# Sharing out the low halves of the scaled activations between GpSimd and VectorE, with another instruction order

## The chip, the cores and the metric

The kernel runs on the 8 cores of one Trainium2 chip. Each core takes 8 of the 64 graphs and holds all the weights; the cores exchange nothing. The metric is the device time in microseconds of the slowest core. The profile is that of core 2, the slowest of the eight in the profiled execution.

## The reference, cut to what matters

Four layers, each a graph part and a mixture of experts, each added to `x` of shape (64, 128, 128):

```
x = x + attention(layernorm(x));     x = x + experts_0(layernorm(x))   # 8 experts, hidden 512, relu
x = x + conv_and_lstms(layernorm(x)); x = x + experts_1(layernorm(x))  # 8 experts, hidden 128, gelu
x = x + edge_attention(layernorm(x)); x = x + experts_2(layernorm(x))  # 16 experts, hidden 256, relu
x = x + hops(layernorm(x));          x = x + experts_3(layernorm(x))   # 8 experts, hidden 256, gelu
```

Experts are weighted by the top two of a softmax over their gates. The LSTM part runs four LSTMs of 1, 2, 3 and 4 steps one after the other.

## The kernel before

The 8 graphs of a core are two groups of four (512 columns each). Everything runs transposed, with 128 partitions of features and 512 columns of tokens, and each group has work tiles, PSUM banks and semaphores of its own, so that one group's graph part can run beside the other's mixture.

All experts are computed for all tokens. A mixture is cut into units of 128 hidden features: 32 in layer 0, 8 in layer 1, 32 in layer 2, 16 in layer 3, so 88 for each group and 176 in all. For near-fp32 precision every operand of these products is split into a high half (rounded to fp32r) and a low half (the rest), and a product is three matmuls: high by high, low by high, high by low. A unit `k` goes through these steps, each a class of its own:

- `Up` (TensorE, L917 to L919): three matmuls of tokens by first weights into one of two PSUM banks.
- `Hid` (ScalarE, L972): bias and activation, from PSUM into one of `NS` = 5 work tiles.
- `Spread` (TensorE, L946): once for each expert, its routing weight spread over all partitions in PSUM.
- `Scale` (VectorE, L990): activation times routing weight.
- `High` (ScalarE, L1006): the high half of the scaled activation.
- `Low` (L1023): scaled activation minus high half. `is_pooled` sends it to GpSimd where the unit's number modulo 8, counted through all of the group's layers, is in `POOLED`, and to VectorE where not. Each engine counts its own lows on its own semaphore, and `lows` turns a unit into that count.
- `Down` (TensorE, L1069 to L1071): three matmuls of the halves by second weights, summed over all units in one PSUM bank. It waits for the unit's low half.

`Tail` turns the sum back and adds it to `x`. Beside this, `Split` cuts weights into halves (ScalarE high at L460; low on VectorE and GpSimd in turn at L469, and the LSTM weights' low on VectorE at L471), `EdgeTables`, `OutputBiases`, `LayerOneTables` and `HopParts` prepare tables, and `Norm` (L507 to L539) goes through VectorE, GpSimd and ScalarE.

No engine chooses what to run next: `merged` writes one order for all engines before launch. It repeatedly takes, of all rows of work whose next tick has its needs planned, the one with the smallest rank. The rank is the planned start (from the costs that each class gives, such as 1.25 for a low on GpSimd and 0.6 on VectorE, and 0.4 for each hand-over) plus the class's entry in `YIELD`. `DELAY` holds back a row's first tick, `GAP` spaces a row's ticks. Each engine then issues its instructions in that order and waits on semaphores, so an instruction that isn't ready holds up all that stand behind it on its engine. The two graph rows of layer 0 start from `setup`, whose own delay thus moves the origin of the whole plan.

Of the kernel before, what the change touches and what calls it, by code (L numbers as in the profile page):

```python
# [47 lines left out]
class Layer:  # L48


    def __init__(self, n, experts, tiles, act, weighting, residual):
        self.n, self.E, self.HT, self.act, self.weighting, self.residual = n, experts, tiles, act, weighting, residual
        self.K = experts * tiles
# [769 lines left out]
class Mixture:  # L823


    NS, UPS = 5, 2
    POOLED = (1, 3, 5, 7)

    def __init__(self, chip, routing, split, former):
        self.former, self.side = former, routing.side  # L830
# [24 lines left out]
    def lows(self, u, pooled):  # L855

        mine = [i for i in range(8) if (i in self.POOLED) == pooled]
        return u // 8 * len(mine) + sum(i < u % 8 for i in mine)

    def is_pooled(self, u):  # L860
        return u % 8 in self.POOLED

# [1085 lines left out]
def ticks_of(*stages):  # L1948

    return [(stage, t) for stage in stages for t in range(stage.ticks)]  # L1950
# [4 lines left out]

YIELD = {"biases.OutputBiases": 1.09, "chain00.Attention": -0.129, "chain00.Norm": -1.105,
# [23 lines left out]
DELAY = {"chain01": 33.22, "chain10": 16.52, "chain11": 0.91, "chain20": 0.08, "chain30": 3.85, "chain31": 0.01,  # L1982
         "mix00": 66.05, "mix01": 93.27, "mix10": 22.98, "mix11": 179.95, "mix20": 190.43, "mix21": 160.29,
         "mix30": 28.88, "setup": 40.65, "layer_one": 16.5, "tables": 0.55, "split0": 37.55, "biases": 52.35,
         "split1": 12.22, "hop_parts": 42.19, "split2": 8.46, "split3": 79.04}
GAP = {"tables": 9.49, "split1": 2.87, "split2": 1.38, "split3": 3.23}


class Row:


    def __init__(self, name, stages, after=None):
        self.name, self.ticks, self.delay, self.gap = name, ticks_of(*stages), DELAY.get(name, 0.0), GAP.get(name, 0.0)
        self.after = [after] if isinstance(after, tuple) else list(after or ())
# [3 lines left out]
def merged(rows):  # L1998
# [7 lines left out]
    while True:  # L2006
        best = None
        rows = [row for row in rows if row.at < len(row.ticks)]
        for row in rows:
# [4 lines left out]
            if all(tick in ended for tick in needs):  # L2014
                ready = max([row.clock] + [ended[tick] + (row.delay if row.at == 0 and tick in row.after else 0.0) for tick in needs])
                start = min([max(ready, free[engine]) for engine, _ in stage.costs(t) if engine.isupper()], default=ready)
                rank = start + YIELD.get(f"{row.name}.{type(stage).__name__}", 0.0)
                if best is None or rank < best[0]:
# [209 lines left out]
```

## Time and profile before

| | us |
|---|---|
| median of 3 runs | 513.24 (512.97 to 515.61) |
| profiled execution | 513.02 |
| its span, core 2 (slowest) | 511.3 |
| spans of the 8 cores | 505.7 to 511.3 |
| TensorE matmul busy | 442.0 (86%) |
| VectorE busy | 350.9 (69%) |
| ScalarE busy | 350.0 (68%) |
| GpSimd busy | 189.3 (37%) |

The profiled execution lies 0.2 us under the median, and 1.7 us of it are outside the span. "Busy" is the time in which an engine had an instruction in work; a matmul of 512 columns is shown with 0.39 to 0.40 us, while two follow each other every 0.23 us, since they are pipelined. Roughly, 0 to 50 us are loads, attention and tables, 50 to 155 us the mixture of layer 0 (for both groups), 155 to 245 us convolutions and LSTMs, 245 to 300 us the mixture of layer 1, from about 300 us the edge attention and then, from 330 to 440 us, the mixture of layer 2, and after that hops and the mixture of layer 3.

### The profile page before, as it was taken

What the parts mean: (1) busy time and instruction counts of PE and PEld (TensorE: products, weight loads), DVE (VectorE), ACT (ScalarE), POOL (GpSimd) and SP (SyncE); (2) the same over time, 40 slices, a digit from 0 to 9 for tenths busy, and PEclk for the clock granted to TensorE, in tenths of its full rate; (3) what the DMA queues carried; (4) which work ended last, traced back from release to release, by engine and by line L of the source; (5) the groups of instructions that cost most, each with busy time, mean ns of one, the idle gap of its engine ahead of it and who ended that gap; (6) DMA issues with size and microseconds to landing.
All of it is one profiled execution on the core that took longest, in us unless ns stands there. A gap on an engine that the chain in (4) does not pass through costs nothing.

```text
span 511.3 us, 8660 instructions; the slowest of 8 cores (505.7 to 511.3 us)
## 1 busy us (share of the span) xinstructions
PE 442.0 (86%) x2041; PEld 347.5 (68%) x2041; DVE 350.9 (69%) x881; ACT 350.0 (68%) x693; POOL 189.3 (37%) x188
## 2 busy tenths in 40 slices
PE   2748899999998787884889877999999999999996
PEld 2536686767876667773656755787888788667775
DVE  1786998987874456666576542677867857786774
ACT  2546899787894576653576824669787869866974
POOL 2553535264553001202124512056445545245243
PEclk9956999999998999885599996899999999999899
DMA  8950000000004600000400000000000000000001
GB/s 215 329 189 3 0 2 1 1 1 1 0 2 124 206 1 1 2 0 1 167 0 2 0 2 0 2 0 3 1 0 2 1 2 3 0 1 1 2 0 42
DMA packets 2929, 16.72 MB, mean 33 GB/s; under 512 B 321, under 2 KB 449, under 8 KB 1218
## 3 DMA queue, kind: packets, MB, share of 16 engines
q1 hardware_dynamic: 2882, 16.18, 9.8%
q8 instruction: 19, 0.31, 0.3%
q14 instruction: 28, 0.23, 0.2%
HBM read 15.65 MB, written 0.52 MB: 32 GB/s over the span
## 4 chain that ended last, share of the span: by engine, by line
PE 64%; DVE 12%; ACT 10%; issue 9%; POOL 2%; DMA 1%; DVEq 0%; POOLq 0%; ACTq 0%; SPq 0%
PE group_psum L917 7%; PE group_psum L919 7%; PE group_psum L918 7%; PE group_psum L1069 6%; PE group_psum L1070 6%; PE group_psum L1071 6%; PE group_psum L946 4%; PE group_psum L556 2%; PE group_psum L1306 2%; DVE group_work L990 2%; PE group_psum L1326 2%; DVE group_hid_low L1023 1%; ACT group_hid_high L1006 1%; ACT big_high L460 1%; PE group_psum L712 1%
## 5 line engine op out<-in xcount | busy, mean ns | idle before, releaser
L1023 POOL TENSOR_TENSOR group_hid_low<-group_work,group_hid_high 128x512 fp32r<-128x512 f32 x88 | 121.7, 1385 | 151.9 <-ACT group_hid_high L1006 151.8
L972 ACT ACTIVATE group_work<-group_psum,constants 128x512 f32<-128x512 f32 x176 | 117.7, 684 | 27.9 <-PE group_psum L1071 14.2
L990 DVE TENSOR_TENSOR group_work<-group_work,group_psum 128x512 f32<-128x512 f32 x176 | 116.0, 683 | 29.9 <-PE group_psum L946 16.4
L1006 ACT ACTIVATE group_hid_high<-group_work 128x512 fp32r<-128x512 f32 x176 | 106.0, 626 | 26.8 <-DVE group_work L990 25.6
L1023 DVE TENSOR_TENSOR group_hid_low<-group_work,group_hid_high 128x512 fp32r<-128x512 f32 x88 | 66.6, 758 | 21.0 <-ACT group_hid_high L1006 19.9
L917 PE MATMUL group_psum<-tokens_high,big_high 128*128 128x512 f32 x128 | 55.0, 429 | 1.2 <-ACT group_work L972 1.1
L1069 PE MATMUL group_psum<-group_hid_high,big_high 128*128 128x512 f32 x128 | 52.6, 411 | 3.5 <-DVE group_hid_low L1023 1.8
L918 PE MATMUL group_psum<-tokens_low,big_high 128*128 128x512 f32 x128 | 51.9, 405 | 0.0
L919 PE MATMUL group_psum<-tokens_high,big_low 128*128 128x512 f32 x128 | 51.8, 405 | 0.0
L1070 PE MATMUL group_psum<-group_hid_low,big_high 128*128 128x512 f32 x128 | 50.5, 394 | 0.0
L1071 PE MATMUL group_psum<-group_hid_high,big_low 128*128 128x512 f32 x128 | 50.3, 393 | 0.0
L469 POOL TENSOR_TENSOR big_low<-big_raw,big_high 128x512 fp32r<-128x512 f32 x16 | 22.3, 1402 | 65.3 <-ACT big_high L460 65.3
L946 PE MATMUL group_psum<-group_own_weights,selector 128*128 128x512 f32 x80 | 33.4, 420 | 4.3 <-DVE group_work L990 2.2
L523 ACT ACTIVATE group_work<-x_all,group_shift,group_rstd 128x128 f32<-128x128 f32 x64 | 26.3, 482 | 14.1 <-POOL group_shift L539 14.1
L1069 PEld LDWEIGHTS group_psum<-group_hid_high,big_high 128*128 128x128 f32 x128 | 24.1, 188 | 13.1 <-issue 8.2
L917 PEld LDWEIGHTS group_psum<-tokens_high,big_high 128*128 128x128 f32 x128 | 24.9, 195 | 9.1 <-issue 3.9
L919 PEld LDWEIGHTS group_psum<-tokens_high,big_low 128*128 128x128 f32 x128 | 24.9, 194 | 6.2
L918 PEld LDWEIGHTS group_psum<-tokens_low,big_high 128*128 128x128 f32 x128 | 25.0, 195 | 5.1 <-issue 0.2
L1071 PEld LDWEIGHTS group_psum<-group_hid_high,big_low 128*128 128x128 f32 x128 | 24.1, 188 | 5.6
L1070 PEld LDWEIGHTS group_psum<-group_hid_low,big_high 128*128 128x128 f32 x128 | 24.1, 188 | 5.1 <-issue 0.5
L556 PE MATMUL group_psum<-constants,group_work 128*128 128x128 f32 x72 | 17.7, 350 | 9.9 <-DVE group_work L1475 6.4
L946 PEld LDWEIGHTS group_psum<-group_own_weights,selector 128*128 128x128 f32 x80 | 15.0, 188 | 14.2 <-issue 11.4
(282 smaller groups left out, 884.7 us busy)
## 6 DMA issues: line engine op xcount, KB each, us to landing
big_raw<-in_experts SPq DMA_DIRECT2D x8, 1024.0 KB, 13.7
mid_raw<-in_lstm SPq DMA_DIRECT2D x2, 1024.0 KB, 22.5
mid_raw<-in_experts SPq DMA_DIRECT2D x2, 1024.0 KB, 7.9
small_raw<-in_experts SPq DMA_DIRECT2D x1, 1024.0 KB, 26.2
constants<-in_constants SPq DMA_DIRECT2D x1, 972.5 KB, 7.7
x_all<-in_x SPq DMA_DIRECT2D x2, 256.0 KB, 5.8
out<-x_all SPq DMA_DIRECT2D x2, 256.0 KB, 2.1
constants<-in_constants SPq DMA_DIRECT2D x1, 359.0 KB, 5.8
```

The source lines that it names most:

```text
L556: mm = pe.transpose(tile_of(fill.psum, b), tile_of(source, b), chip.const("ident"))
L917: pe.matmul(bank, w.high[:, mix.first(k)], high_x, start=True, stop=False)
L918: pe.matmul(bank, w.high[:, mix.first(k)], low_x, start=False, stop=False)
L919: pe.matmul(bank, w.low[:, mix.first(k)], high_x, start=False, stop=True).then_inc(mix.up_ready, 1)
L946: pe.matmul(mix.side.spread[:, :], chip.selector[:, e:e + 1].to_broadcast([P, P]), chip.own_weights[mix.g][:, :], start=True, stop=True).t ...
L972: act.activation(mix.hidden(k), mix.side.up[k % mix.UPS][:, :], mix.layer.act, bias=self.chip.const(f"b1_{mix.layer.n}")[:, k:k + 1]).then ...
L990: dve.tensor_tensor(mix.hidden(k), mix.hidden(k), mix.side.spread[:, :], ALU.mult).then_inc(mix.scaled_ready, 1)
L1006: act.activation(mix.halves(k)[0], mix.hidden(k), ACT.Copy).then_inc(mix.high_ready, 1)
L1023: return engine.tensor_tensor(low, mix.hidden(k), high.bitcast(F32), ALU.subtract)
L1069: pe.matmul(bank, w.high[:, mix.second(k)], high, start=False, stop=False)
L1070: pe.matmul(bank, w.high[:, mix.second(k)], low, start=False, stop=False)
L1071: pe.matmul(bank, w.low[:, mix.second(k)], high, start=False, stop=(k == mix.K - 1)).then_inc(mix.down_ready, 1)
```

## The change

`POOLED` loses an entry and moves another: GpSimd makes the low halves of units 1, 4 and 7 of each eight in place of 1, 3, 5 and 7; VectorE makes the others. The waits of `Down` and the counts of `lows` follow by themselves. `YIELD`, `DELAY` and `GAP` have other numbers, so that `merged` writes another order for all engines. No operation is added or removed. The diff, with the entries of the tables that the text speaks of:

```
-    POOLED = (1, 3, 5, 7)
+    POOLED = (1, 4, 7)
...
-         "chain10.AddHidden": -1.07, ... "chain11.AddHidden": -7.426,
+         "chain10.AddHidden": -0.896, ... "chain11.AddHidden": -4.146,
...
-         "hop_parts.HopParts": 7.73,
+         "hop_parts.HopParts": 27.844,
...
-         "mix10.Hid": -1.162, ... "mix10.Low": -0.135, "mix10.Scale": -13.516,
+         "mix10.Hid": -4.765, ... "mix10.Low": -1.087, "mix10.Scale": -11.309,
...
-         "mix11.Low": 1.268, ... "mix30.Low": -12.298, ... "mix31.Low": -12.197,
+         "mix11.Low": -7.587, ... "mix30.Low": -4.997, ... "mix31.Low": -6.177,
...
-         "setup.Setup": -27.375,
+         "setup.Setup": -31.746,
...
-DELAY: "setup": 40.65, "split0": 37.55, "biases": 52.35, "hop_parts": 42.19, "split2": 8.46, "split3": 79.04
+DELAY: "setup": 62.94, "split0": 43.83, "biases": 53.75, "hop_parts": 68.5, "split2": 13.83, "split3": 73.23
...
-GAP = {"tables": 9.49, "split1": 2.87, "split2": 1.38, "split3": 3.23}
+GAP = {"tables": 12.02, "split0": 0.31, "split1": 1.92, "split2": 1.05, "split3": 2.88}
```

## Rows read from the trace of the kernel before

**Rows 1.** The page: span, busy time by engine, 40 slices of PE and its clock.
```profile
span 511.3 us, 8660 instructions; the slowest of 8 cores (505.7 to 511.3 us)
...
PE 442.0 (86%) x2041; PEld 347.5 (68%) x2041; DVE 350.9 (69%) x881; ACT 350.0 (68%) x693; POOL 189.3 (37%) x188
...
PE   2748899999998787884889877999999999999996
...
PEclk9956999999998999885599996899999999999899
```

**Rows 2.** Windows by stage: us, busy of PE, PEld, DVE, ACT, POOL, clock, DMA, GB/s.
```profile
0.00:50.00 50.00, 28.99 (x99) 22.23 (x99) 31.51 (x106) 22.61 (x51) 20.37 (x31) 0.80 0.60 188
50.00:80.00 30.00, 28.11 (x127) 21.37 (x127) 25.55 (x43) 26.29 (x56) 12.79 (x12) 1.00 0.00 1
80.00:120.00 40.00, 36.89 (x160) 27.21 (x160) 37.31 (x85) 32.60 (x64) 20.29 (x17) 1.00 0.00 1
120.00:155.00 35.00, 34.89 (x154) 27.82 (x153) 26.84 (x48) 31.18 (x57) 19.90 (x17) 1.00 0.00 1
155.00:245.00 90.00, 66.31 (x387) 57.65 (x385) 51.40 (x141) 49.30 (x128) 11.28 (x15) 0.87 0.16 50
245.00:300.00 55.00, 47.52 (x208) 34.80 (x208) 33.05 (x107) 36.74 (x67) 18.89 (x18) 0.90 0.09 35
...
330.00:440.00 110.00, 109.72 (x514) 88.66 (x514) 82.94 (x194) 87.50 (x159) 54.41 (x47) 1.00 0.00 1
440.00:511.00 71.00, 64.79 (x282) 48.41 (x280) 48.81 (x113) 50.82 (x89) 28.32 (x26) 0.98 0.02 8
```

**Rows 3.** The page: the chain that ended last, by engine.
```profile
PE 64%; DVE 12%; ACT 10%; issue 9%; POOL 2%; DMA 1%; DVEq 0%; POOLq 0%; ACTq 0%; SPq 0%
```

**Rows 4.** The page's costliest groups: busy and mean of one, idle before and releaser.
```profile
L1023 POOL TENSOR_TENSOR group_hid_low<-group_work,group_hid_high 128x512 fp32r<-128x512 f32 x88 | 121.7, 1385 | 151.9 <-ACT group_hid_high L1006 151.8
...
L1023 DVE TENSOR_TENSOR group_hid_low<-group_work,group_hid_high 128x512 fp32r<-128x512 f32 x88 | 66.6, 758 | 21.0 <-ACT group_hid_high L1006 19.9
...
L918 PE MATMUL group_psum<-tokens_low,big_high 128*128 128x512 f32 x128 | 51.9, 405 | 0.0
```

**Rows 5.** The line L1023 in the whole trace: duration min/median/max in ns.
```profile
L1023 POOL TENSOR_TENSOR group_hid_low<-group_work,group_hid_high x88: 1267/1298/2236, 53.6 to 504.3; 128x512 fp32r<-128x512 f32 x88
L1023 DVE TENSOR_TENSOR group_hid_low<-group_work,group_hid_high x88: 654/691/1771, 53.9 to 503.6; 128x512 fp32r<-128x512 f32 x88
```

**Rows 6.** What PE waited for: us in total, times, longest.
```profile
PE group_psum L556 <- DVE group_work L1475: 6.4, 2, 4.0
...
PE group_psum L1069 <- DVE group_hid_low L1023: 2.0, 5, 0.7
...
PE group_psum L1069 <- POOL group_hid_low L1023: 1.8, 5, 0.6
```

**Rows 7.** Groups by line from 80 to 120 us, VectorE: busy, mean of one.
```profile
L1023 DVE TENSOR_TENSOR group_hid_low<-group_work,group_hid_high 128x512 fp32r<-128x512 f32 x12 | 11.1, 924 | 0.4 <-ACT group_hid_high L1006 0.2
L471 DVE SCALAR_TENSOR_TENSOR mid_low<-mid_raw,mid_high 128x128 fp32r<-128x128 f32 (+1 forms) x10 | 7.4, 775 | 0.0
```

**Rows 8.** The line L1023 from 80 to 120 us: duration min/median/max in ns.
```profile
L1023 DVE TENSOR_TENSOR group_hid_low<-group_work,group_hid_high x12: 682/688/1592, 81.5 to 120.0; 128x512 fp32r<-128x512 f32 x12
```

**Rows 9.** Instructions in order of time, VectorE and GpSimd: start, us, instruction.
```profile
93.76 1.51 DVE L1023 TENSOR_TENSOR group_hid_low<-group_work,group_hid_high 128x512 fp32r<-128x512 f32 x1
95.19 1.85 DVE L471 SCALAR_TENSOR_TENSOR mid_low<-mid_raw,mid_high 128x128 fp32r<-128x128 f32 x2
...
101.95 0.76 DVE L471 SCALAR_TENSOR_TENSOR mid_low<-mid_raw,mid_high 128x128 fp32r<-128x128 f32 x2
...
93.18 3.24 POOL L1023 TENSOR_TENSOR group_hid_low<-group_work,group_hid_high 128x512 fp32r<-128x512 f32 x2 [4.08 <-ACT group_hid_high L1006]
...
504.29 1.29 POOL L1023 TENSOR_TENSOR group_hid_low<-group_work,group_hid_high 128x512 fp32r<-128x512 f32 x1 [1.17 <-ACT group_hid_high L1006]
```

**Rows 10.** Instructions in order of time, PE after the LSTMs.
```profile
248.15 0.63 PE L918 MATMUL group_psum<-tokens_low,small_high 128*128 128x512 f32 x1
```

More of the change, by code:

```diff
@@ L1954 @@
 HOP = 0.4
-YIELD = {"biases.OutputBiases": 1.09, "chain00.Attention": -0.129, "chain00.Norm": -1.105,
[23 rows of a table removed]
[L1982 to L1985, printed above, removed]
-GAP = {"tables": 9.49, "split1": 2.87, "split2": 1.38, "split3": 3.23}
+YIELD = {"biases.OutputBiases": 1.403, "chain00.Attention": 0.173, "chain00.Norm": -0.785,
[23 rows of a table added]
+DELAY = {"chain00": 0.07, "chain01": 32.48, "chain10": 15.92, "chain11": 0.97, "chain21": 0.66, "chain30": 6.64,
[3 rows of a table added]
+GAP = {"tables": 12.02, "split0": 0.31, "split1": 1.92, "split2": 1.05, "split3": 2.88}
 class Row:
```

49 rows, old and new, of tables (DELAY, YIELD) are left out of this document.

## The prediction

> **What bounds the kernel now.** I first read the page's busy times and slices [rows 1]. TensorE is busy 442.0 of 511.3 us, and its slices stand at 8 or 9 tenths except at the start, around the LSTMs and at two seams; VectorE has 69%, GpSimd only 37%. Then the chain that ended last [rows 3]: 64% of it is TensorE, 12% VectorE, 2% GpSimd. Busy shares are averages over stages with different limits, so I cut the span into stages [rows 2]. The 511.3 - 442.0 = 69 us in which TensorE is idle lie almost all in a few of them: 21.0 us (50.00 - 28.99) before the mixture of layer 0, 23.7 us (90.00 - 66.31) under the LSTMs, 7.5 us (55.00 - 47.52) in the mixture of layer 1, 6.2 us in the last 71 us. From 330 to 440 us, in layer 2, it is idle for 0.3 us of 110. The mixture of layer 0, 50 to 155 us, has 1.9 + 3.1 + 0.1 = 5.1 us of idle TensorE, and there VectorE is the engine to watch: from 80 to 120 us it is busy 37.3 of 40 us, while TensorE is idle for 3.1.
>
> So where lows are made, TensorE is the bound nearly everywhere, and VectorE stands close behind it from 80 to 120 us. GpSimd is far from being the bound: it sat 151.8 us before its 88 lows, waiting for ScalarE's high half [rows 4]. What it has is latency: its low takes 1298 ns in the median, VectorE's 691 ns [rows 5]. TensorE waited for a low on GpSimd only 5 times, 1.8 us in all, and for one on VectorE 5 times, 2.0 us [rows 6].
>
> **What the diff moves.** Units 3 and 5 of each eight go from GpSimd to VectorE, unit 4 goes the other way. Each group has 88 units, eleven eights: for both groups 44 lows leave GpSimd and 22 come to it, net 22. GpSimd's lows lose 22 x 1.385 = 30.5 us of busy time [rows 4], and VectorE gains 22 x 0.691 = 15.2 us [rows 5]; its share goes from 69% to about 72%. By layers the net move is 8 (layer 0), 2 (layer 1), 8 (layer 2) and 4 (layer 3). The first unit of a mixture (0) stays on VectorE and the last (7) on GpSimd, so the kernel's very last low, 1.29 us on GpSimd at 504.29 [rows 9], isn't shortened: nothing is won at the end.
>
> **Term 1, the waits for lows: 0.** A low that leaves GpSimd is ready 1298 - 691 = 607 ns sooner if VectorE is free. Half of GpSimd's lows leave, which takes 0.9 of the 1.8 us [rows 6]; the 22 that come bring back 22/88 of it, 0.45; 22 more on VectorE add 22/88 of its 2.0 us, 0.5. That is 0.9 - 0.45 - 0.5, about nothing. The five tiles that a unit may be ahead by hide the rest; if that cover were gone, the two lines' whole 3.8 us would be at stake.
>
> **Term 2, VectorE in layer 0: +0.5 us (between 0 and +5.5).** From 80 to 120 us there are 24 lows, 12 on each engine [rows 7, 8]. Three of eight leave GpSimd 9, so VectorE gets 3 more: 3 x 0.69 = 2.1 us, where it has 2.7 us left. Queued behind such a low stand the scalings, the other group's tables and LSTM weights; TensorE waits for the scaling through its high half. But the rows show a relief. VectorE's lows take 924 ns in the mean there, though 688 in the median [rows 7, 8]. The slow ones stand beside GpSimd's: at 93.76 a low took 1.51 us and at 95.19 a pair of LSTM lows 1.85, while GpSimd worked on lows from 93.18 for 3.24 us; a pair without one beside it took 0.76 at 101.95 [rows 9]. The excess is 12 x (0.924 - 0.688) = 2.8 us on the lows and 7.4 - 5 x 0.76 = 3.6 us on the five pairs, 6.4 us for 12 lows of GpSimd, at most 0.53 each. Three fewer give back up to 1.6, so 2.1 - 1.6 = +0.5. With no relief and no slack, the eight moved lows of the whole stage cost 8 x 0.69 = 5.5; with slack outside 80 to 120 us (VectorE has 30.0 - 25.55 = 4.5 and 35.0 - 26.84 = 8.2 us left there [rows 2]) they cost nothing.
>
> What the row shows as slow VectorE lows beside GpSimd's is also a rule of the Trainium skill, in "SBUF — State Buffer", section "Who interferes with whom": a VectorE instruction with two SBUF inputs contends with a GpSimd instruction that reads SBUF. Against this change speaks "Perfetto Trace Analysis", section "Optimizing Scalar/DVE Operations": where VectorE is saturated, work may be handed to GpSimd, which would make term 2 the full +2.1; its next sentence, that the two share a read port so that this might not help, would make it +0.5, and the 924 ns are nearer to that.
>
> **Term 3, lows in layers 1, 2 and 3: 0.** From 330 to 440 us TensorE is idle for 0.3 us and VectorE busy for 82.9 of 110 [rows 2]; some 7 of the net moves add 4.8 us to it and leave 22 free. There is nothing to win, and nothing is lost while VectorE keeps up. The last 71 us have 22 us of VectorE free for the other moves.
>
> **Term 4, the new order: -1.9 us (between -6.4 and +6.4).** No row shows what another order costs. It can matter only where TensorE isn't already full: before 50 us, under the LSTMs, in layer 1 and at the end, 21.0 + 23.7 + 7.5 + 6.2 = 58 us of idle time [rows 2]. Much of the tables' change is one shift: setup's delay grows by 22.29, and with it the start of both graph rows, so most other delays only stand differently to that origin. What is left: the hop tables come later (they belong to layer 3 and cost GpSimd little), weight splits and biases come earlier against the chain, AddHidden of group 1 is less urgent, and the activations and lows of layer 1's mixtures (`mix10.Hid`, `mix11.Low`) are more urgent. The last falls into 245 to 300 us, where TensorE is idle for 7.5; I take a quarter of that. As ends I take the largest single wait behind the graph parts, 6.4 us in two waits for the LSTMs' sums [rows 6], gone altogether or there once more.
>
> **The sum.** Against the profiled execution's 513.0: 0 + 0.5 + 0 - 1.9 = -1.4, so 511.6. The profiled execution lies 0.2 under the median, so I forecast 511.8 us.
>
> **The rivals.**
> - A, the order closes the seam after the LSTMs. For: the 6.4 us there wait for group sums only [rows 6], and after them TensorE runs at half its clock, a matmul in 0.63 us at 248.15 [rows 10] against 0.405 in the mean over the kernel [rows 4]; the page's clock shows 5 tenths around it [rows 1]. A shorter pause there gives both. Against: an LSTM is a chain of small steps, which no order shortens. Time: 511.8 - 6.4 + 1.9, about 507.
> - B, relief from GpSimd counts on the path. The lows on VectorE lose 88 x (758 - 691) ns = 5.9 us over the kernel [rows 4, 5], the LSTM pairs 3.6. A quarter of the 9.5 goes, 2.4, and if the stage is bound by VectorE it shows in full in place of +0.5: 511.8 - 2.4 - 0.5, about 509. Against: outside layer 0 VectorE isn't the bound.
> - C, on the other side: VectorE becomes the bound of layer 0. It decides once its work from 80 to 120 us passes 40 us: 37.3 + 2.1 is 39.4 without relief, and an order that draws one more pair of LSTM lows (0.76) into the stretch passes it. Then each of the eight moved lows is paid, 5.5 us, and term 4 is used up: 513.2 + 5.5 - 1.9 to 513.2 + 5.5, 517 to 519.
> - D, the order opens a seam: one more pause of 6.4 us before a graph part: 513.2 + 6.4, about 519.5, or less if other seams close.
>
> That the change doesn't do what it says can be left out: the list alone decides which engine issues a low.
>
> **How the numbers follow.** A difference of about 0.5%, 2.6 us, is what a measurement of this kernel can tell from no change. Forecast (within 0.5%): 0.38. A 0.24 and B 0.14, both faster by more: 0.38 together. C 0.14 and D 0.10, slower by more: 0.24. The forecast's own range is 510.7 to 515.8. Eight in ten takes in A and B with a little more (a half-clock seam that closes gives more than the wait alone), so 505; and C and most of D, so 519.
>
> **What would show it.** GpSimd's L1023 with 66 instructions and VectorE's with 110; GpSimd's busy time some 30 us lower, VectorE's up by less than 15.2 (relief) or by all of it (none); VectorE's mean for L1023 under 758 ns. From 80 to 120 us: TensorE idle under 4 us if term 2 is right, over 6 for C. From 330 to 440 us no idle TensorE either way. Under the LSTMs and from 245 to 300 us, less idle time and fewer half-clock slices for A, more for D. I am wrong if the layer 0 mixture ends over 3 us later at the same start, or if the graph parts move by more than the 6.4 us.

## The result

The changed kernel takes 529.07 us in the median (528.22 to 530.45), the kernel before 513.11 (512.49 to 515.61): a ratio of 1.0317 with a 95% interval of 1.0294 to 1.0341. It is slower by 16 us, outside the range that was given. Some runs of a kernel had one die at a lower clock; ratios leave them out, and where a spread is wide below it is named. In the profiled executions the median of the eight cores' spans went from 509.8 to 522.6 us and the slowest core from 511.3 to 528.8, so some 13 us are lost on every core and the rest on the slowest one.

The page of the changed kernel, beside [rows 1]:

```profile
span 528.8 us, 8660 instructions; the slowest of 8 cores (521.8 to 528.8 us)
...
PE 450.5 (85%) x2041; PEld 351.1 (66%) x2041; DVE 370.7 (70%) x903; ACT 352.8 (67%) x693; POOL 159.8 (30%) x166
...
PE   2638998999996988775989877999999999979897
...
PEclk9976999999999798975589967799999999999999
```

VectorE has its 22 instructions more and GpSimd 22 fewer. VectorE's busy time grew by 370.7 - 350.9 = 19.8 us, more than the 15.2 forecast. TensorE runs the same 2041 matmuls, yet is busy for 450.5 - 442.0 = 8.5 us longer: it spent more time at its lower clock (between slices 13 and 26 there are more slices of 5 to 7 tenths; the core's mean granted clock is 0.914 where it was 0.930, which makes some 91 us of the span at 1.2 GHz in place of 72). And it is idle for 528.8 - 450.5 = 78.3 us, 9 more than the 69 before. The windows by stage, cut where this kernel's stages lie, beside [rows 2]:

```profile
50.00:160.00 110.00, 103.14 (x449) 77.95 (x449) 97.95 (x182) 92.84 (x178) 44.51 (x39) 1.00 0.00 1
160.00:250.00 90.00, 66.93 (x380) 58.35 (x379) 49.94 (x144) 49.02 (x127) 10.40 (x15) 0.83 0.17 55
250.00:310.00 60.00, 52.13 (x213) 39.95 (x214) 35.40 (x104) 37.54 (x67) 16.09 (x16) 0.81 0.07 25
...
340.00:455.00 115.00, 112.78 (x519) 88.09 (x519) 89.89 (x185) 89.38 (x159) 42.64 (x39) 1.00 0.00 1
455.00:528.00 73.00, 64.16 (x283) 47.20 (x282) 53.73 (x134) 51.01 (x90) 23.07 (x22) 0.99 0.02 8
```

By these windows no stage stands out: before 50 us TensorE is idle for 24.4 us where it was 21.0, in the mixture of layer 0 for 6.9 where it was 5.1, from 340 to 455 us for 2.2 where it was 0.3, at the end for 8.8 where it was 6.2, and the mixture of layer 1 stands at a clock of 0.81 where it had 0.90. But the windows of the two kernels hold different work at their borders; the stretches between fixed instructions, in the table further down, place the loss. The costliest groups, beside [rows 4], and what TensorE waited for, beside [rows 6]:

```profile
L1023 POOL TENSOR_TENSOR group_hid_low<-group_work,group_hid_high 128x512 fp32r<-128x512 f32 x66 | 88.7, 1343 | 185.2 <-ACT group_hid_high L1006 185.2
...
L1023 DVE TENSOR_TENSOR group_hid_low<-group_work,group_hid_high 128x512 fp32r<-128x512 f32 x110 | 85.0, 785 | 13.7 <-ACT group_hid_high L1006 13.2
```

```profile
PE group_psum L946 <- DVE group_work L990: 6.9, 14, 1.6
...
PE group_psum L1069 <- DVE group_hid_low L1023: 3.5, 7, 0.7
...
PE group_psum L1069 <- POOL group_hid_low L1023: 0.8, 1, 0.8
```

The waits for the lows themselves are 3.5 + 0.8 = 4.3 us against 3.8. What grew most is a wait that the prediction had no row for: L946, the spread of the next expert's weight, waits for VectorE's scalings of the expert before, 6.9 us in 14 times; in the kernel before the same wait was 2.2 us in 5.

### The profile page after: what moved, and what is told of

Its sections match the earlier page's. It is cut to its first block, busy times and chain, and to the rows that moved or that the text cites. A ratio compares the mean times of both kernels' runs of the same rounds, so it can differ in the third digit from the quotient of the medians.

```text
span 528.8 us, 8660 instructions; the slowest of 8 cores (521.8 to 528.8 us)
## 1 busy us (share of the span) xinstructions
PE 450.5 (85%) x2041; PEld 351.1 (66%) x2041; DVE 370.7 (70%) x903; ACT 352.8 (67%) x693; POOL 159.8 (30%) x166
## 4 chain that ended last, share of the span: by engine, by line
PE 58%; DVE 16%; issue 11%; ACT 10%; POOL 2%; DMA 1%; DVEq 1%; ACTq 0%; SPq 0%; POOLq 0%
PE group_psum L917 6%; PE group_psum L1069 6%; PE group_psum L919 6%; PE group_psum L918 6%; PE group_psum L1070 5%; PE group_psum L1071 5%; DVE group_work L990 4%; PE group_psum L946 3%; ACT group_work L972 2%; DVE group_hid_low L1023 2%; PE group_psum L556 2%; PE group_psum L1306 2%; PE group_psum L1326 1%; PE group_psum L712 1%; ACT big_high L460 1%
## 5 line engine op out<-in xcount | busy, mean ns | idle before, releaser
L1023 POOL TENSOR_TENSOR group_hid_low<-group_work,group_hid_high 128x512 fp32r<-128x512 f32 x66 | 88.7, 1343 | 185.2 <-ACT group_hid_high L1006 185.2
L1006 ACT ACTIVATE group_hid_high<-group_work 128x512 fp32r<-128x512 f32 x176 | 107.1, 627 | 27.6 <-DVE group_work L990 26.4
L1023 DVE TENSOR_TENSOR group_hid_low<-group_work,group_hid_high 128x512 fp32r<-128x512 f32 x110 | 85.0, 785 | 13.7 <-ACT group_hid_high L1006 13.2
L1069 PE MATMUL group_psum<-group_hid_high,big_high 128*128 128x512 f32 x128 | 52.4, 409 | 3.3 <-DVE group_hid_low L1023 3.3
L946 PE MATMUL group_psum<-group_own_weights,selector 128*128 128x512 f32 x80 | 34.8, 437 | 7.8 <-DVE group_work L990 6.9
L1069 PEld LDWEIGHTS group_psum<-group_hid_high,big_high 128*128 128x128 f32 x128 | 24.0, 188 | 12.5 <-issue 7.8
L946 PEld LDWEIGHTS group_psum<-group_own_weights,selector 128*128 128x128 f32 x80 | 15.4, 193 | 20.4 <-issue 17.9
L556 PE MATMUL group_psum<-constants,group_work 128*128 128x128 f32 x72 | 16.5, 342 | 10.2 <-DVE group_work L1475 6.2
```

The lines of the kernel that those rows point to most:

```text
L556: mm = pe.transpose(tile_of(fill.psum, b), tile_of(source, b), chip.const("ident"))
L946: pe.matmul(mix.side.spread[:, :], chip.selector[:, e:e + 1].to_broadcast([P, P]), chip.own_weights[mix.g][:, :], start=True, stop=True).t ...
L1006: act.activation(mix.halves(k)[0], mix.hidden(k), ACT.Copy).then_inc(mix.high_ready, 1)
L1023: return engine.tensor_tensor(low, mix.hidden(k), high.bitcast(F32), ALU.subtract)
L1069: pe.matmul(bank, w.high[:, mix.second(k)], high, start=False, stop=False)
```

## The experiments

The change has two parts, the split and the order. The planner mixes them, since it plans with the cost of a low on its engine. So the first two kernels freeze the order: the planner counts a low as one split has it, and the engines execute the other. Both therefore have lows at places that were planned for the other engine. Theories: S, the split costs; O, the order costs; M, a split costs only in an order that wasn't planned for it.

**e1, the split alone.**

```
-    POOLED = (1, 3, 5, 7)
+    POOLED, PLANNED = (1, 4, 7), (1, 3, 5, 7)
...
-        return [("G", 1.25) if self.mix.is_pooled(self.mix.units + k) else ("V", 0.6)]
+        return [("G", 1.25) if (self.mix.units + k) % 8 in self.mix.PLANNED else ("V", 0.6)]
```

> The order of the kernel before, frozen (planned as if units 1, 3, 5 and 7 were on GpSimd), with the new split (1, 4, 7) executed. Theory S (the split costs: VectorE becomes the bound of the layer 0 mixture): 519 to 529 us, most of the 16 us. Theory O (the new order costs, the split is nothing): 511 to 515 us. Theory M (the split costs only in an order that was not planned for it): between, 515 to 520 us, with VectorE's lows late for TensorE.

Measured: 523.41 us, ratio 1.0204 (1.0144 to 1.0264), +10.9 us. The order is unchanged. The time lies in the range of S and above that of M; where it is lost, the table further down shows.

**e2, the order alone.** The same edit to the changed kernel, with `POOLED, PLANNED = (1, 3, 5, 7), (1, 4, 7)`.

> The order of the changed kernel, frozen, with the old split (1, 3, 5, 7) executed. Theory O: 527 to 531 us, as the changed kernel. Theory S: 511 to 517 us, nearly as before. Theory M: 520 to 526 us.

Measured: 533.81 us (527.11 to 543.23, no interval). With the old split the new order is no faster than with its own (529.07), although VectorE has 22 lows fewer. So the new order with the old split costs at least 14 us (527.11 against 512.46), as theory O says, and the two parts don't add up: 10.9 and at least 14 make 16.

**e3 and e4, each table with the other split, planned anew.** e3 is the kernel before with `POOLED = (1, 4, 7)` and nothing else; e4 is the changed kernel with `POOLED = (1, 3, 5, 7)`.

> The tables (YIELD, DELAY, GAP) of the kernel before, with the new split, and the planner run anew with the split's costs: the order differs from both. Theory O (the tables make the order bad): 511 to 517 us. Theory S: 525 to 531 us. If any order that wasn't searched for costs (theory U, untuned order), 517 to 530 us though the tables are the old ones.

> The tables of the changed kernel with the old split, planned anew. Theory O: 527 to 531 us. Theory S: 511 to 517 us. Theory U: 517 to 530 us and not ordered with the split.

Measured: e3 537.6 us, ratio 1.0475 (1.0409 to 1.0541); e4 540.84, ratio 1.0553 (1.0468 to 1.0638). Both are slower than either kernel, and slower than the 517 to 530 us that I gave an order that wasn't searched for; they are so with old and with new tables, so it isn't the new entries as such. To leave the old order as it stands (e1) is 14 us better than to plan it anew with the old tables (e3).

**d4, the old split and rounded tables.** Every entry of the three tables is rounded to one decimal, such as:

```
-"chain10.Lstm": 0.005, ... "mix10.Scale": -13.516, ... "mix00": 66.05
+"chain10.Lstm": 0.0, ... "mix10.Scale": -13.5, ... "mix00": 66.0
```

> The kernel before with its split, every entry of YIELD, DELAY and GAP rounded to one decimal, and planned anew: nothing is changed on purpose, but the order is another one. Theory U (an order that wasn't searched for on the chip costs, whatever it holds): 520 to 540 us, as the two kernels that were planned anew with a table that wasn't made for their split. Theory T (it is the new tables' own entries that cost): 511 to 516 us.

Measured: 562.5 us in the median; the four runs lie between 546.22 and 580.57, so I take only that the least of them is 33 us over the kernel before. A change that means nothing gives another order and costs more than the whole change did. It is one rounding only, but the good times hang on one particular order, and not on the rough size of the entries.

The next three stay in the old order and ask which lows cost. Theories: L, VectorE's load; P, lows at places that were planned for the other engine.

**d1, 22 more lows on VectorE.**

```
+            if (self.mix.units + k) % 8 == 0:
+                self.extra(dve, k)    # the same subtraction into a spare tile
             self.low_half(dve, k).then_inc(self.mix.low_ready[0], 1)
```

> The kernel before, split and order untouched, but VectorE makes the low of unit 0 of each eight twice (the first time into a spare tile): 22 more lows on VectorE, as many as the new split gives it net, each at a place where the order has a VectorE low anyway. Theory L (the 10.9 us that the split costs in the old order are VectorE's load): 520 to 525 us. Theory P (they come from lows that stand in VectorE's queue at places that were planned for GpSimd): 511 to 516 us.

Measured: 531.0 us, ratio 1.0338 (1.0279 to 1.0397). It looks like L and more. But its trace shows that it isn't the price of a moved low (the lines are shifted in this kernel: its L1081 is L1069 before):

```profile
L1024 DVE TENSOR_TENSOR group_hid_low<-group_work,group_hid_high 128x512 fp32r<-128x512 f32 x88 | 76.1, 865 | 12.3 <-ACT group_hid_high L1007 11.6
...
L1032 DVE TENSOR_TENSOR spare<-group_work,group_hid_high 128x512 fp32r<-128x512 f32 x22 | 17.9, 814 | 7.2 <-ACT group_hid_high L1007 7.1
```

```profile
PE group_psum L1081 <- DVE group_hid_low L1024: 11.3, 12, 2.2
```

GpSimd keeps its 88 lows, and VectorE's own lows rise from 758 to 865 ns in the mean [rows 4]. And the extra one stands ahead of unit 0's low, so TensorE waits 11.3 us for lows of VectorE in place of 2.0 [rows 6].

**d2 and d3, other units frozen into the old order**: `POOLED = (1, 4, 5, 7)` and `POOLED = (1, 3, 4, 5, 7)`, with `PLANNED = (1, 3, 5, 7)` as in e1.

> The order before, frozen; units 1, 4, 5 and 7 on GpSimd, so unit 3 goes to VectorE and unit 4 to GpSimd: 22 lows each way, no net load. Theory L: 511 to 514 us. Theory P: 516 to 522 us.

> The order before, frozen; units 1, 3, 4, 5 and 7 on GpSimd: 22 lows fewer on VectorE, none moved into its queue; unit 4 gets GpSimd's latency and three units in a row are there. Theory L: 503 to 511 us, faster. Theory P: 511 to 514 us if only lows that come into VectorE's queue cost; 515 to 522 us if GpSimd's latency at an unplanned place costs as well.

Measured: d2 519.5 us, ratio 1.0131 (1.0067 to 1.0195), with no net load; d3 517.14, ratio 1.007 (1.0047 to 1.0093), with 22 lows fewer on VectorE. Load alone explains neither; P has both in its ranges. In d3 TensorE waits longer for GpSimd's lows, 4.0 us against 1.8 [rows 6]:

```profile
PE group_psum L1069 <- POOL group_hid_low L1023: 4.0, 9, 1.3
...
PE group_psum L946 <- DVE group_work L990: 2.8, 7, 0.9
```

**g1, units 3 and 5 to VectorE without unit 4 to GpSimd**: `POOLED = (1, 7)`, frozen into the old order.

> The order before, frozen; units 1 and 7 on GpSimd, so units 3 and 5 go to VectorE and unit 4 stays there: 44 more lows on VectorE, none on GpSimd at an unplanned place. Theory S2 (the two halves of the split cost by themselves and add up: 523.4 less the 4.3 us that unit 4 on GpSimd costs alone): 518 to 521 us. Theory L (VectorE's load is what costs, twice the net load of the new split): 528 to 536 us. If unit 4 on GpSimd was the whole cost: 512 to 515 us.

Measured: 518.3 us, ratio 1.0103 (1.0042 to 1.0164), +5.8 us. With the +4.3 of d3 that is 10.1, against the 10.9 of e1: within their intervals the two halves of the split add up. Theory L falls with it, since 44 lows more on VectorE cost half of what the net 22 of e1 cost. And in this kernel VectorE's lows are faster:

```profile
PE 441.8 (85%) x2041; PEld 345.8 (67%) x2041; DVE 367.9 (71%) x925; ACT 350.2 (68%) x693; POOL 130.7 (25%) x144
...
L1023 DVE TENSOR_TENSOR group_hid_low<-group_work,group_hid_high 128x512 fp32r<-128x512 f32 x132 | 92.4, 715 | 21.2 <-ACT group_hid_high L1006 20.4
...
L471 DVE SCALAR_TENSOR_TENSOR mid_low<-mid_raw,mid_high 128x128 fp32r<-128x128 f32 (+1 forms) x16 | 7.4, 504 | 0.0
```

VectorE's busy time rises by 17.0 us for 44 lows, 0.39 us each and not 0.69; its lows take 715 ns in place of 758, and the LSTM weights' lows 504 where the kernel before had a mean of 641 over the same 16. It is no rule that fewer lows on GpSimd make VectorE's faster: e1 has 66 there, and VectorE's take 797 ns. What the traces show is who stands beside whom. In every kernel here, on every core, a low on VectorE with no GpSimd instruction beside it took at most 696 ns; those with one beside them took up to 1.8 us, and 774 ns in the mean in g1, 788 in the kernel before, 925 in e1.

**f1 and f2, the split in some layers only**, frozen into the old order, with a list of splits by layer in place of `POOLED`.

```
-    POOLED = (1, 3, 5, 7)
+    SPLITS = [(1, 4, 7), (1, 3, 5, 7), (1, 3, 5, 7), (1, 3, 5, 7)]    # f1; f2 has the new one in layers 2 and 3
```

> The order before, frozen; the new split in layer 0 only (8 of the net 22 lows). Theory V (VectorE is nearly full in layer 0, so the lows cost there): 516 to 521 us. Theory Q (in layer 0 the relief from GpSimd pays for them; they cost in layers 2 and 3, where TensorE has no idle time and waits for a scaling that stands behind a low): 513 to 515 us.

> The order before, frozen; the new split in layers 2 and 3 only (12 of the net 22 lows). Theory V: 512 to 515 us. Theory Q: 518 to 522 us, with TensorE waiting longer for the scalings ahead of the spreads.

Measured: f1 514.78 us, ratio 1.0014 (0.9983 to 1.0046), no difference; f2 522.04, ratio 1.0194 (1.0126 to 1.0262), nearly all of e1's. So in the old order the split costs little in layer 0, where VectorE was nearly full, and most of its price in layers 2 and 3, where VectorE had time. Two windows each, layer 2's mixture and the rest, first of the kernel before (core 0), then of f2 (core 4), at like clocks (0.933 and 0.934 over the span):

```profile
344.00:442.00 98.00, 96.94 (x444) 77.89 (x443) 73.31 (x175) 79.46 (x144) 46.96 (x42) 1.00 0.01 1
...
442.00:509.00 67.00, 61.77 (x268) 46.24 (x266) 46.12 (x108) 47.35 (x83) 27.07 (x25) 0.97 0.02 9
```

```profile
347.00:448.00 101.00, 97.93 (x442) 77.24 (x441) 78.53 (x182) 78.84 (x142) 36.42 (x34) 1.00 0.01 1
...
448.00:520.00 72.00, 61.85 (x265) 45.04 (x263) 49.53 (x111) 47.31 (x83) 21.72 (x21) 0.98 0.02 8
```

TensorE's idle time goes from 1.1 to 3.1 us and from 5.2 to 10.2, so more is lost in the second window, where TensorE was not full, than in the first; VectorE is busy for only 78% and 69% of the stretch. In f2's second window TensorE waited for the scalings (0.2 us in the kernel before), for the routing of a graph part (not at all before) and for GpSimd's lows (0.3 before); its lines stand one lower than before:

```profile
PE group_psum L947 <- DVE group_work L991: 1.8, 2, 1.1
PE group_psum L719 <- DVE group_work L820: 1.8, 1, 1.8
PE group_psum L1070 <- POOL group_hid_low L1024: 0.6, 1, 0.6
```

In e1's whole trace the wait for scalings is 5.9 us, 12 times, and those for lows 6.0 (2.4 on VectorE, 3.6 on GpSimd), 2.2 + 3.8 = 6.0 before and 11.9 now [rows 6]:

```profile
PE group_psum L946 <- DVE group_work L990: 5.9, 12, 0.9
...
PE group_psum L1069 <- POOL group_hid_low L1023: 3.6, 7, 0.8
PE group_psum L1069 <- DVE group_hid_low L1023: 2.4, 5, 0.7
```

That the spreads' wait grows because a scaling stands behind a moved low fits the code (in layers 2 and 3 there is a spread every two units, in layer 0 every four), but no run took that wait away, so it is argued and not shown.

**h1, h5 and h3, the two orders spliced.** The order of one kernel up to a point, then all remaining ticks in the order of the other, with each kernel's split in its part:

```
+        head = planned(AFTER)                     # h5 and h3: BEFORE
+        head = head[:head.index(marker)]          # second LSTM; h5: Edges; h3: Hops; of the first group
+        done = set(head)
+        order = head + [tick for tick in planned(BEFORE) if tick not in done]    # h5 and h3: AFTER
```

> Order and split of the changed kernel up to the second LSTM of the first group, order and split of the kernel before from there on. Theory R (each stretch of the new order costs by itself; by the traces the part up to the LSTMs is 4 us longer): 516 to 518 us. If the loss comes from the later stages only: 512 to 514 us; if a bad start is caught up or carried on: under 512 or over 520 us.

> Order and split of the kernel before up to the edge attention of the first group, those of the changed kernel from there on. Theory R (by the traces 8.5 us are lost in the edge attention, with more time at half clock, and 5 in layer 3, 1.5 won in layer 2): 523 to 526 us. If the new order is bad only as a whole: 513 to 518 us.

> Order and split of the kernel before up to the hops of the first group, those of the changed kernel from there on. Theory R (each stretch costs by itself; by the traces some 5 us of the changed kernel's loss come after the mixture of layer 2): 516 to 519 us. If the loss from the edge attention on is all in the edge attention and layer 2: 512 to 515 us.

Measured: h1 517.5 us, ratio 1.0082 (1.0049 to 1.0115); h5 521.76, ratio 1.0163 (1.0102 to 1.0224); h3 518.73, ratio 1.0111 (1.0042 to 1.018). The new order and split cost 4.8 us up to the LSTMs and 9.0 from the edge attention on (under the 523 to 526 that I gave h5), 6.2 of these from the hops on. That is 13.8 of the 16 us, and the intervals are wide enough to hold the rest.

Where each kernel loses can be read from the starts of the Downs, which stand in every kernel (L1069 here). The table has the stretches between them, in the mean of the eight cores of the profiled execution: us in the kernel before, and how much longer in the others.

| stretch | before | e1 | f2 | e2 | h1 | h5 | h3 | changed |
|---|---|---|---|---|---|---|---|---|
| start to last Down of layer 0 | 157.1 | +2.0 | -0.2 | +2.3 | +2.5 | -0.2 | 0.0 | +2.8 |
| to first Down of layer 1 | 102.6 | -0.8 | +0.7 | +1.4 | +1.8 | +0.7 | +1.1 | +1.2 |
| to last Down of layer 1 | 35.8 | +1.1 | +0.2 | -0.1 | +0.1 | -1.3 | 0.0 | -0.3 |
| seam, to first Down of layer 2 | 36.2 | -0.3 | -0.3 | +4.4 | +0.3 | +3.4 | -0.1 | +4.8 |
| to last Down of layer 2 | 110.2 | +4.7 | +4.7 | +1.4 | -0.2 | +0.3 | -2.1 | +0.4 |
| seam, to first Down of layer 3 | 3.6 | 0.0 | 0.0 | +7.8 | 0.0 | +7.7 | +7.7 | +7.7 |
| to last Down of layer 3 | 57.9 | +3.6 | +4.3 | -0.2 | +0.3 | -2.5 | -1.4 | -2.2 |

The split in the old order (e1, f2) lengthens the mixtures of layers 2 and 3 and no seam. The changed kernel does the reverse: its mixtures of layers 2 and 3 are no longer than before, and it loses in the two seams ahead of them, the edge attention and the hops, 12.5 us in all, of which layer 3 gives 2.2 back. Both seams come with the new order, with the old split as well (e2); the one at layer 3 comes with the order from the hops on (h3), the one at layer 2 needs the order from the edge attention on (h5). Ahead of layer 1's mixture it loses 4.0 us, as h1 does (4.3). So that f2 and h5 cost the same 9 us is chance: they lose it at different places. And e1's cost in layers 2 and 3 hangs on the order too, since it is gone in the changed kernel's. That speaks for theory M, but to plan with the split isn't enough: e3 was planned with it, on the old tables, and its layer 2 is 5.9 us longer.

At the seam to layer 3, group 0's hops start 33.4 us before layer 2's last Down in the old order (core 0), and 24.4 us before it in the changed kernel (core 3). Which entries of the tables put them there was not tested. The seam to layer 2 and the one to layer 3 on the slowest cores, before and after:

```profile
298.20:334.00 35.80, 29.75 (x145) 23.17 (x145) 16.92 (x62) 17.14 (x35) 5.22 (x8) 0.81 0.01 1
...
444.10:447.70 3.60, 3.44 (x17) 2.58 (x16) 3.03 (x8) 2.99 (x6) 1.30 (x1) 1.00 0.00 0
```

```profile
303.50:346.00 42.50, 35.14 (x153) 27.20 (x152) 19.11 (x66) 17.33 (x35) 7.83 (x10) 0.72 0.00 1
...
456.40:467.80 11.40, 8.38 (x35) 5.35 (x35) 8.63 (x35) 7.17 (x12) 1.38 (x3) 1.00 0.00 0
```

At the first seam TensorE is busy for 5.4 us longer with 8 matmuls more, at a clock of 0.72 where it had 0.81; at the second it is idle for 3.0 us where it was 0.2, and has 18 matmuls more. Whether the lower clock makes the first seam longer or follows from it stays open. In ten-microsecond steps around the second, changed kernel:

```profile
450.00:460.00 10.00, 9.26 (x45) 6.61 (x44) 8.89 (x35) 6.73 (x13) 2.58 (x2) 1.00 0.01 2
460.00:470.00 10.00, 6.86 (x25) 4.32 (x26) 7.80 (x24) 5.24 (x10) 3.07 (x4) 1.00 0.00 1
```

No kernel tried is faster than the kernel before.

## Why the prediction was wrong, by its own steps

The step that failed is term 4, the order, in its size and in its place.

**Term 4 (the order, -1.9, between -6.4 and +6.4).** I bounded it by the largest single pair of waits, as if an order could open or close one seam, and let it matter only where TensorE had idle time: before 50 us, under the LSTMs, in layer 1 and at the end. The runs show two seams, 4.8 us ahead of layer 2's mixture and 7.7 ahead of layer 3's, with the new order and not with the old one. The first lies at 300 to 330 us, a stretch that the term left out; the second had 3.6 us in all, with 0.2 of them idle. Together they pass the +6.4, and e2 has the whole order, with the old split, at 14 us or more. e3, e4 and d4, orders that differ by a split or by a rounding, cost 25 to 33 us and more: the idle time of a searched order does not bound what another one costs. Among the entries that the term did not weigh are the delays of layer 2's mixtures (`mix20` from 190.43 to 331.81, `mix21` from 160.29 to 106.08); that they make the seams is not shown.

**Term 1 (waits for lows, 0)** came out small, 4.3 us against 3.8 in the changed kernel. The reason given for it is weaker than that: a low's place is not free, since in the old order the same split raises these waits from 3.8 to 6.0, and a low of unit 4 on GpSimd at a place planned for VectorE costs by itself (d3, +4.3 us, by its interval 2.4 to 4.8).

**Term 2 (layer 0, +0.5, between 0 and +5.5)** held as a range: f1 gives +2.0 with an interval that takes in nothing, and in the changed kernel layer 0's last Down is 2.8 us later. From 80 to 120 us VectorE is busy for 37.3 us, as before, and TensorE idle for 2.8, under the 4 that was named. The rule of the Trainium skill ("SBUF — State Buffer", "Who interferes with whom") that a VectorE instruction with two SBUF inputs contends with a GpSimd instruction that reads SBUF agrees with the traces: VectorE's lows take at most 696 ns with no GpSimd instruction beside them and up to 1.8 us with one. But the relief that was taken from it, so much for each low that leaves GpSimd, does not follow.

**Term 3 (layers 1 to 3, 0)** holds in the changed kernel, where no mixture of these layers is longer by more than 0.4 us. It does so by the order and not by the reason given, that VectorE had time: in the old order the same split costs 9.3 us in layers 2 and 3 (f2), with VectorE busy for 78% and 69% there. That its queue is in order, and the moved lows stand ahead of scalings and graph steps that TensorE waits for, is argued from the code and the waits.

**The rivals.** D, a new seam before a graph part, had the mechanism right, but one seam of 6.4 us, and gave it 0.10. B expected VectorE's lows to get faster; they went from 758 to 785 ns. C put the loss into layer 0 with VectorE full, where 2.8 us are lost and VectorE is no busier. A's seam after the LSTMs did not close (6.2 us of waits against 6.4). None reached 529; each moved one thing alone. **The signs**: the counts 66 and 110 came as said, GpSimd's busy time fell by 29.5 us. VectorE's rose by 19.8 where relief was to keep it under 15.2: 13 of its 110 lows took over 1 us, against 7 of 88 before, and e1 shows the same in the old order (15 of 110), so it comes with the split. The graph parts moved by more than the 6.4 us at the seam to layer 3, which was one of the signs of being wrong.

TensorE's longer busy time, 8.5 us on the slowest core and 6.4 between the medians of the eight cores (440.5 and 446.9), goes with time at the lower clock. h1 has 442.8 and h5 441.4 in the median, so the two stretches hold half of it; where the rest belongs stays open. e1 has 441.4, and its TensorE is idle for 78.1 us where it was 68.8, so its loss is nearly all idle time.

## What to carry to other kernels

Where one order for all engines was searched out, price a change of it by trying a meaningless change of the order first, not by the idle time that is left: here rounding the tables cost 33 us and more. To move an operation between engines in such a kernel, split the question: freeze the order and move it, one layer at a time, but don't take that price for the price in another order. And compare the stretches between fixed instructions, kernel by kernel, before summing times: two changes that cost the same 9 us lost it at different places.

## What the runs showed of the hardware

The same subtraction of 128x512 on VectorE took at most 696 ns where no GpSimd instruction ran beside it, and up to 1.8 us where one did, in all kernels here. So what a low adds to VectorE's busy time differs from run to run: 44 more with 44 fewer on GpSimd (g1) added 17.0 us, 0.39 each; 22 more with 22 fewer (e1) 364.3 - 350.9 = 13.4, 0.61 each; 22 more with GpSimd's 88 left in place (d1) 374.1 - 350.9 = 23.2, 1.05 each:

```profile
PE 445.1 (84%) x2041; PEld 345.6 (65%) x2041; DVE 374.1 (71%) x903; ACT 351.6 (67%) x693; POOL 190.2 (36%) x188
```

The number of lows on GpSimd does not decide it: VectorE's take 756 ns in the mean beside 88 of them in d2, 865 in d1.
